# A fused Swin block in which q and k are made from a transposed input without gaps, v from a copy with gaps, and the stages stand in another order

## The edit

hT_hi and hT_lo become 97 x 392 without gaps, and so do q and k. Two new ScalarE stages copy both into tiles with gaps (hT_hi_apart, hT_lo_apart), from which v is made; v's first pair waits for both copies. All five engines get a new order of stages, and the pipeline starts two steps ahead instead of three. The diff, cut to its core, with TensorE's order in full (the orders on the other engines are left out; on ScalarE lo_apart(s + 1) and hi_apart(s + 1) stand near the end of the step):

```diff
-AHEAD, BEHIND = 3, 3
+AHEAD, BEHIND = 2, 3
...
-        hT_hi = sb("hT_hi", [AUG, PAIRS, 2, PAD], F32R)
-        hT_lo = sb("hT_lo", [AUG, PAIRS, 2, PAD], F32R)
+        hT_hi = sb("hT_hi", [AUG, BTOK], F32R)
+        hT_lo = sb("hT_lo", [AUG, BTOK], F32R)
+
+        hT_hi_apart = sb("hT_hi_apart", [AUG, PAIRS, 2, PAD], F32R)
+        hT_lo_apart = sb("hT_lo_apart", [AUG, PAIRS, 2, PAD], F32R)
...
-        q_sb = sb("q_sb", [128, 2, CH, PAIRS, 2, EVEN])
-        k_sb = sb("k_sb", [128, 2, CH, PAIRS, 2, EVEN])
+        q_sb = sb("q_sb", [128, 2, CH, BTOK])
+        k_sb = sb("k_sb", [128, 2, CH, BTOK])
...
                 eng.wait_ge(hT_made, b.count(1, 1))
-                eng.activation(hT_hi[0:DIM, :, :, 0:TOK].rearrange("p a w i -> p (a w) i"),
-                               qk_ps[0:DIM, 0:BTOK].rearrange("p (n i) -> p n i", i=TOK), ACT.Copy).then_inc(hT_hi_ready, 1)
+                eng.activation(hT_hi[0:DIM, :], qk_ps[0:DIM, 0:BTOK], ACT.Copy).then_inc(hT_hi_ready, 1)
+
+            def set_apart(dst, src, ready):
+                eng.activation(dst[0:DIM, :, :, 0:TOK].rearrange("p a w i -> p (a w) i"),
+                               src[0:DIM, :].rearrange("p (n i) -> p n i", i=TOK), ACT.Copy).then_inc(ready, 1)
+
+            @stage
+            def hi_apart(b):
+
+                eng.wait_ge(hT_hi_ready, b.count(1, 1))
+
+                if some(n := b.count(PAIRS)):
+                    eng.wait_ge(v_made, n)
+                set_apart(hT_hi_apart, hT_hi, hi_apart_ready)
+
+            @stage
+            def lo_apart(b):
+
+                eng.wait_ge(hT_ready, b.count(1, 1))
+
+                if some(n := b.count(PAIRS)):
+                    eng.wait_ge(v_made, n)
+                set_apart(hT_lo_apart, hT_lo, lo_apart_ready)
...
                 eng.wait_ge(hT_hi_ready, b.count(1, 1))
-                lo, hi = [t[0:DIM, :, :, 0:TOK].rearrange("p a w i -> p (a w) i") for t in (hT_lo, hT_hi)]
-                eng.tensor_tensor(lo, qk_ps[0:DIM, 0:BTOK].rearrange("p (n i) -> p n i", i=TOK), hi.bitcast(F32),
-                                  ALU.subtract).then_inc(hT_ready, 1)
+                if some(n := b.count(1)):
+                    eng.wait_ge(lo_apart_ready, n)
+                eng.tensor_tensor(hT_lo[0:DIM, :], qk_ps[0:DIM, 0:BTOK], hT_hi[0:DIM, :].bitcast(F32), ALU.subtract)\
+                   .then_inc(hT_ready, 1)
...
-                three_passes(qk_ps[:, 0:PAIRS * 2 * EVEN].rearrange("p (n i) -> p n i", i=EVEN),
-                             (wqkv_hi[:, cols], wqkv_lo[:, cols]),
-                             [t[:, :, :, 0:EVEN].rearrange("p a w i -> p (a w) i") for t in (hT_hi, hT_lo)])\
+                three_passes(qk_ps[:, 0:BTOK], (wqkv_hi[:, cols], wqkv_lo[:, cols]), (hT_hi[:, :], hT_lo[:, :]))\
                     .then_inc(qk_made, 1)
 
             @stage
             def v_pair(b, p):
 
+                if p == 0:
+                    eng.wait_ge(hi_apart_ready, b.count(1, 1))
+                    eng.wait_ge(lo_apart_ready, b.count(1, 1))
 
...
-                three_passes(v_ps[:, 0:INNER], [t[:, p].rearrange("p w i -> p (w i)") for t in (hT_hi, hT_lo)],
+                three_passes(v_ps[:, 0:INNER], [t[:, p].rearrange("p w i -> p (w i)") for t in (hT_hi_apart, hT_lo_apart)],
...
             def step(s):
+                scores(s - 1, 2)
+                probs_times_v(s - 2, 3)
+                qk_chunk(s, 0)
+                transpose_probs(s - 1, 0, 0)
                 up_chunk(s - 3, 2)
                 qk_chunk(s, 1)
-                transpose_probs(s - 1, 1, 0)
+                transpose_probs(s - 1, 0, 1)
+                project(s - 2, 3)
+                qk_chunk(s, 2)
                 probs_times_v(s - 1, 0)
                 scores(s - 1, 3)
-                qk_chunk(s, 2)
-                project(s - 1, 0)
-                h2T_block(s - 2)
-                transpose_probs(s - 1, 1, 1)
                 qk_chunk(s, 3)
                 down_block(s - 3)
                 qk_chunk(s, 4)
+                h2T_block(s - 2)
+                transpose_probs(s - 1, 1, 0)
+                project(s - 1, 0)
+                qk_chunk(s, 5)
+                transpose_probs(s - 1, 1, 1)
                 v_pair(s, 0)
-                up_chunk(s - 2, 0)
-                qk_chunk(s, 5)
-                v_pair(s, 1)
-                transpose_probs(s - 1, 2, 0)
-                probs_times_v(s - 1, 1)
                 if s.is_block(0):
                     pos_and_w1_row()
                 scores(s, 0)
-                v_pair(s, 2)
+                probs_times_v(s - 1, 1)
+                transpose_probs(s - 1, 2, 0)
+                v_pair(s, 1)
+                up_chunk(s - 2, 0)
                 transpose_probs(s - 1, 2, 1)
                 project(s - 1, 1)
+                v_pair(s, 2)
                 scores(s, 1)
                 probs_times_v(s - 1, 2)
                 transpose_probs(s - 1, 3, 0)
                 v_pair(s, 3)
                 up_chunk(s - 2, 1)
-                project(s - 1, 2)
                 transpose_probs(s - 1, 3, 1)
                 hT_block(s + 1)
-                scores(s, 2)
-                probs_times_v(s - 1, 3)
-                transpose_probs(s, 0, 0)
-                qk_chunk(s + 1, 0)
-                project(s - 1, 3)
-                transpose_probs(s, 0, 1)
+                project(s - 1, 2)
 
```

More of the change, by code:

```diff
@@ L27 @@
 SPAN = PAD + TOK
-EVEN = TOK + 1
 LN_EPS = 1e-5
@@ L195, in build_swin_block @@
         hT_made, hT_hi_ready, hT_ready = sem("hT_made"), sem("hT_hi_ready"), sem("hT_ready")
+        hi_apart_ready, lo_apart_ready = sem("hi_apart_ready"), sem("lo_apart_ready")
         h2T_made, h2T_hi_ready, h2T_ready = sem("h2T_made"), sem("h2T_hi_ready"), sem("h2T_ready")
@@ L272, in step @@
             def step(s):
-                load(s + 3)
-                if (s + 3).is_block(0):
+                load(s + 2)
+                if (s + 2).is_block(0):
                     load_rest(eng)
-                store(s - 2)
+                store(s - 3)
             run_steps(eng, step)
@@ L287, in _ @@
             eng.memset(minus_half[:, :], -0.5).then_inc(zeroed, 1)
-            eng.memset(hT_lo[:, :, :, :].bitcast(F32), 0.0).then_inc(zeroed, 1)
-            eng.memset(hT_hi[:, :, :, :].bitcast(F32), 1.0).then_inc(zeroed, 1)
+            eng.memset(hT_lo[:, :].bitcast(F32), 0.0).then_inc(zeroed, 1)
+            eng.memset(hT_hi[:, :].bitcast(F32), 1.0).then_inc(zeroed, 1)
+            eng.memset(hT_lo_apart[:, :, :, :].bitcast(F32), 0.0).then_inc(zeroed, 1)
+            eng.memset(hT_hi_apart[:, :, :, :].bitcast(F32), 1.0).then_inc(zeroed, 1)
             def fill_rest():
@@ L387, in step @@
             def step(s):
-                bias_x1(s - 2)
+                rstd_2(s - 2)
+                scale_2(s - 2)
+                divide(s - 1, 1)
+                bias_x(s - 1)
+                subtract_max(s - 1, 3)
+                divide(s - 1, 2)
+                center_1(s + 1)
+                rstd_1(s + 1)
                 if s.is_block(0):
@@ L391, in step @@
                 subtract_max(s, 0)
+                divide(s - 1, 3)
                 scale_1(s + 1)
+                divide(s, 0)
                 subtract_max(s, 1)
-                divide(s, 0)
-                center_1(s + 2)
-                divide(s, 1)
+                bias_x1(s - 2)
+                subtract_max(s, 2)
                 center_2(s - 1)
[L398 to L405, removed]
             run_steps(eng, step)
@@ L445, in take_qk @@
                 if c < CH:
-                    eng.activation(q_sb[:, b.ring(2), c].rearrange("p a w i -> p (a w i)"), qk_ps[:, 0:PAIRS * 2 * EVEN],
+                    eng.activation(q_sb[:, b.ring(2), c], qk_ps[:, 0:BTOK],
                                    ACT.Copy, scale=QK_SCALE).then_inc(qk_ready, 1)
                 else:
-                    eng.activation(k_sb[:, b.ring(2), c - CH].rearrange("p a w i -> p (a w i)"),
-                                   qk_ps[:, 0:PAIRS * 2 * EVEN], ACT.Copy).then_inc(qk_ready, 1)
+                    eng.activation(k_sb[:, b.ring(2), c - CH], qk_ps[:, 0:BTOK], ACT.Copy).then_inc(qk_ready, 1)
             @stage
@@ L499, in step @@
             def step(s):
+                take_qk(s, 4)
+                if (s - 2).is_block(0):
+                    w1_upper()
+                h2T_upper(s - 2)
+                take_pT(s - 1, 1, 0)
+                take_qk(s, 5)
+                take_pT(s - 1, 1, 1)
+                take_v(s, 0)
+                exponential(s - 1, 3)
+                take_pT(s - 1, 2, 0)
+                take_oT(s - 1, 1)
                 take_v(s, 1)
-                take_oT(s - 1, 1)
-                take_pT(s - 1, 2, 0)
+                square(s - 2, 0)
                 take_pT(s - 1, 2, 1)
                 tanh(s - 2, 0)
+                exponential(s, 0)
                 take_v(s, 2)
+                take_pT(s - 1, 3, 0)
                 take_oT(s - 1, 2)
-                exponential(s, 0)
```

(62 more changed lines are left out.)

## The program it belongs to

```python
x = x + _window_attention(_ln(x, ln1_g, ln1_b), w_qkv, pos_emb, w_out, b_out)
h = _ln(x, ln2_g, ln2_b)
h = gelu(h @ w_mlp1 + b_mlp1) @ w_mlp2 + b_mlp2
return x + h
# _window_attention: shifted 7x7 windows, 12 heads of 32
q, k, v = split(x @ w_qkv)                                # 96 -> 3 x 384
dots = einsum('bhwid,bhwjd->bhwij', q, k) * 32 ** -0.5    # 49 x 49 per head and window
dots = dots + pos_emb[rel] + masks
attn = softmax(dots)
out = einsum('bhwij,bhwjd->bhwid', attn, v) @ w_out + b_out
```

## The kernel as it stood

| what | before |
|---|---|
| median of three runs | 2703.84 us (2702.24 to 2711.01) |
| profiled execution, its span | 2707.13 us, 2705.3 us |
| TensorE matmul, busy | 2653.5 us (98%) |
| TensorE weight load, busy | 2495.4 us (92%) |
| VectorE, busy | 2184.5 us (81%) |
| GpSimd, busy | 2113.1 us (78%) |
| ScalarE, busy | 1906.6 us (70%) |
| TensorE clock granted, mean | 0.991 of full speed |
| TensorE idle, first 40 us and last 25.3 us | 19.1 us and 13.0 us |

### One profiled run, no edit

How to read it: one execution, slowest core, us unless ns; L and a number is a source line. 1 busy time by engine, 2 the same in 40 slices (tenths; PEclk the granted TensorE clock), 3 DMA queues, 4 the chain that set the end, 5 groups by cost and what they waited for, 6 DMA issues and landing times.

```text
span 2705.3 us, 146144 instructions
## 1 busy us (share of the span) xinstructions
PE 2653.5 (98%) x64394; PEld 2495.4 (92%) x64394; DVE 2184.5 (81%) x6028; ACT 1906.6 (70%) x4357; POOL 2113.1 (78%) x2059
## 2 busy tenths in 40 slices
PE   6999999999999999999999999999999999999997
PEld 5999999999999999999999999999999999999996
DVE  4788888887888888788878888888888888888885
ACT  3677777777777777767777777777777777777774
POOL 5777878787778778777877787887888788788773
PEclk9999999999999999999999999999999999999997
DMA  1000000000000000000000000000000000000000
GB/s 31 14 19 17 19 19 17 18 18 19 17 19 19 17 17 19 19 17 17 19 19 17 17 19 19 17 19 19 17 19 19 17 19 17 19 17 19 19 15 11
DMA packets 31705, 49.13 MB, mean 18 GB/s; under 512 B 5554, under 2 KB 30980, under 8 KB 31076
## 3 DMA queue, kind: packets, MB, share of 16 engines
q1 hardware_dynamic: 30740, 39.34, 4.9%
q10 hardware_dynamic: 336, 0.44, 0.1%
HBM read 20.51 MB, written 19.27 MB: 15 GB/s over the span
## 4 chain that ended last, share of the span: by engine, by line
PE 97%; DVE 1%; issue 1%; POOL 1%; SPq 0%; ACT 0%; DMA 0%; DVEq 0%; ACTq 0%; POOLq 0%
PE qk_ps L802 18%; PE pT_ps L913 13%; PE s_ps L899 13%; PE o_ps L931 12%; PE v_ps L802 11%; PE up_ps L880 10%; PE o_ps L944 10%; PE up_ps L802 8%; PE v_ps L852 2%; PE qk_ps L812 2%; POOL s_sb L376 0%; SPq L238 0%; DMA x_in<-in_x 0%; DVE s_sb L634 0%; POOL probs L383 0%
## 5 line engine op out<-in xcount | busy, mean ns | idle before, releaser
L383 POOL TENSOR_TENSOR probs<-s_sb,s_rec 113x588 f32<-113x588 f32 x512 | 602.4, 1177 | 417.0 <-DVE s_rec L655 404.4
L376 POOL TENSOR_TENSOR s_sb<-s_sb,s_max 113x588 f32<-113x588 f32 x512 | 601.1, 1174 | 80.4 <-DVE s_max L642 66.6
L472 ACT ACTIVATE pT<-pT_ps 113x294 f32<-113x294 f32 x1024 | 424.1, 414 | 220.4 <-PE pT_ps L913 220.2
L913 PE MATMUL pT_ps<-ident,probs 113*113 113x113 f32 x3072 | 501.6, 272 | 3.2 <-issue 1.2
L634 DVE TENSOR_TENSOR s_sb<-s_ps,bias_sb 113x588 f32<-113x588 f32 x512 | 389.1, 760 | 92.9 <-PE s_ps L899 92.7
L463 ACT ACTIVATE s_sb<-s_sb 113x588 f32<-113x588 f32 x512 | 352.4, 688 | 131.4 <-POOL s_sb L376 131.2
L913 PEld LDWEIGHTS pT_ps<-ident,probs 113*113 113x113 f32 x3072 | 415.9, 178 | 23.9 <-POOL probs L383 2.3
L648 DVE TENSOR_REDUCE s_sum<-s_sb 113x12 f32<-113x588 f32 x512 | 391.1, 764 | 27.2 <-ACT s_sb L463 21.4
L642 DVE TENSOR_REDUCE s_max<-s_sb 113x12 f32<-113x588 f32 x512 | 388.9, 760 | 8.8
L899 PE MATMUL s_ps<-k_sb,q_sb 32*49 32x49 f32 x24576 | 392.2, 207 | 0.3 <-DVE s_sb L634 0.3
L708 DVE SCALAR_TENSOR_TENSOR h_arg<-h_arg,up_ps 128x392 f32<-128x392 f32 x384 | 206.9, 539 | 216.1 <-ACT h_arg L491 216.1
(11 more groups left out here) (74 smaller groups left out, 5368.0 us busy)
## 6 DMA issues: line engine op xcount, KB each, us to landing
x_in<-in_x SPq DMA_DIRECT2D x128, 147.0 KB
out<-x SPq DMA_DIRECT2D x128, 147.0 KB
wqkv_raw<-in_w_qkv ACTq DMA_DIRECT2D x1, 432.0 KB, 5.3
w_raw<-in_w_mlp SPq DMA_DIRECT2D x2, 144.0 KB
bias_sb<-in_mask SPq DMA_DIRECT2D x1, 173.0 KB
wout_sb<-in_w_out SPq DMA_DIRECT2D x1, 144.0 KB
pos_sb<-in_pos_emb SPq DMA_DIRECT2D x7, 1.3 KB
ident<-in_identity SPq DMA_DIRECT2D x1, 64.0 KB, 2.3
```

Source lines behind the costliest of these rows:

```text
L376: eng.tensor_tensor(at, at, s_max[:, p].unsqueeze(2).broadcast_to([SPAN, HEADS, TOK]), ALU.subtract).then_inc(shifted, 1)
L383: eng.tensor_tensor(probs[:, p].rearrange("q h w j -> q (h w) j")[:, :, 0:TOK], s_sb[:, p].rearrange("q b c (w j) -> q (b c w) j", w=2), s ...
L472: eng.activation(pT[:, p % 2, CH * half:CH * half + CH].rearrange("q c h i -> q (c h) i"), pT_ps[0:SPAN, 0:CH * 128].rearrange("q (c i) -> ...
L913: last = eng.transpose(pT_ps[0:SPAN, 128 * j:128 * j + SPAN], probs[:, p, CH * half + j].rearrange("q w j -> q (w j)")[:, 0:SPAN], ident[0 ...
```

## On the chip

The kernel needs nearly the same time, 0.41% less.

The kernel after took 2691.47 us (median of seven runs, 2690.55 to 2694.18), the kernel before, run beside it, 2702.49 us (seven runs). The ratio is 0.9959, with a 95% interval of 0.9946 to 0.9972: faster by 0.3% to 0.5%.

What follows compares the result with a forecast made beforehand. The prediction took TensorE to bound the kernel, its chain running through it for 97% of the span. Terms: 2704 - 17 (narrower passes) + 12 (order) - 8 (ends) = 2691 us, range 2664 to 2724 us.

Steps and rivals of the forecast that it cites:

- Eight columns less give 17 us: q and k passes on TensorE: 392 columns in place of 400 save 17 us (18 by mean durations, 15 by starts).
- The copies hide: Two added ScalarE copies a block cost nothing: ScalarE is 70% busy and v's first pair comes long after them.
- Three more breaks between float32r and float32 stages cost 12 us, as two thirds come back: TensorE's order: ten float32r runs a block for seven cost 38 us, two thirds won back, about 12 us lost.
- The ends give 8 us: The ends of the whole execution, outside the steady blocks, may give some 8 us.
- the stages in the middle follow each other nearly without a wait: TensorE mid-run: its stages run nearly without a wait, so its own stream and new waits decide the time.
- The strongest way to the other side: Breaks cost full 38 us, or one tighter hand-over waits 0.3 us a block; near 2725 us; slower had chance 0.20.

## Review

### Why the prediction came out right, and which of its steps did not

**The total.** Forecast were 2691 us, within 2664 to 2724; measured were 2691.47. Its terms were off by more than that: the loss by the order was put at half its size, the gain at the ends was a third of the forecast, and a gain of some 20 us was missing. They cancel, so that the number came out to 1 us is luck; the layout's share, the way and the rough size were reasoned.

**The main cause.** The whole measured gain is the layout's. With the new order alone, in the old layout, the kernel took 2707.7 us, 1.0001 times the kernel before; with the narrower passes in addition, 2691.5 us. (The kernel before itself took 2708.5 us beside the one and 2702.5 beside the other, so this difference of 16 us is loose by some 6; the blocks of the two traces, 20.61 and 20.48 us, give 17.) The order is even in itself because two things of about 20 us stand against each other in it: it removes pauses in which TensorE waits for its next instructions (20 us in the profile before), and its stream of matmuls is longer (23 us).

TensorE's time in one block, start of a stage to start of the next, summed by kind over a block, from the means between 200 and 2600 us with pauses left out (ns):

```
                        old order,   old order,   new order,   new order,
                        400 columns  392 columns  400 columns  392 columns
q and k passes               3779         3599         4010         3846
v passes                     2298         2289         2625         2613
up passes                    1701         1686         1711         1688
down product                 2022         2022         2059         2100
transposed probabilities     2506         2505         2289         2289
transposes of h               770          772          676          676
projection                   2160         2160         2049         2074
scores, products with v      5193         5195         5196         5197
sum                         20429        20228        20615        20483
```

**"Eight columns less give 17 us": right in kind, mis-sized by order.** In the old order, both without pauses, the narrower passes took the kernel from 2690.7 to 2664.7 us, 26 us; nearly all of it is the q and k passes (180 ns a block, 30 ns a chunk). The forecast took 20 ns a chunk, read from a chunk within a run of float32r passes; one that stands alone among float32 stages saves 0.03 to 0.04 us. Whether the gaps add to the eight columns there was not separated. In the new order the passes of q and k give 164 ns, but the down product and the projection take back 66 ns, so that a block gains 0.13 us and the kernel some 17 us: the forecast's size, but by two effects that it didn't have.

**"The copies hide": right.** The two new ScalarE stages take 0.53 us each, and the old order with them, at places of no special choice, got the full gain.

**"Three more breaks between float32r and float32 stages cost 12 us, as two thirds come back": mis-sized.** From old order to new (400 columns, no pauses) the passes of q, k, v and up lose 568 ns a block, and transposes and projection win back 422: three quarters of a sum that was larger than the 300 ns I started from (three breaks of 0.1 us). With 37 ns on the down product 0.18 us a block remain, 0.18 x 128 = 23 us, not 12. The starting sum was too small because it counted runs and not what stands around them: a pass among scores or products with v costs more than one among transposes (in the run of the order alone a q or k chunk took 0.76 us ahead of a product with v, 0.64 ahead of transposes), and the new order puts more there (two v pairs and one q or k chunk now come directly ahead of scores or a product with v, where only transposes and projections did). The Trainium skill, "TensorEngine Tiling (Array Packing)", Key Properties, says that a change of tiling mode drains TensorE; the trace is in line with it: a third of the transposed probabilities takes 0.39 us ahead of a product with v and 0.30 ahead of a projection, though no run separates a drain from the rest of that step.

**"The ends give 8 us": wrong.** They gave 2.8 us of the 16.6 us between the two spans. The other gain wasn't at the ends but in the middle, where I took the idle times to be too small to matter.

**Missing: the pauses.** In the kernel before many of the first 76 blocks stood still for 0.1 to 0.7 us, nearly always inside a product with v, 20.2 us in all between the mean and the median of the blocks ((20.591 - 20.433) x 128). It is TensorE's instruction stream: all 63 pauses inside a stage lie on one spot in every 256 instructions, and each ended 1.2 to 1.6 us after the latest packet of instructions had landed. With one more wait per block and 39 small matmuls ahead of block 0, and the same order and layout, all but three vanished and the kernel took 2690.7 us in place of 2708.5; with 48 small matmuls they came in most blocks (94 pauses), and it took 2722.2 us. The waits of the kernel before do name it ("issue", 9.5 us in 33 times), but 9.5 us is half of it: where modelled ends of matmuls overlap the pause, it isn't counted as idle. The step that failed was to take it that the stages in the middle follow each other nearly without a wait, so that nothing there was left to win. The Trainium skill, "Runtime: NRT & Kernel Launch", Instruction fetch mechanics, says that each engine's instructions are refilled in blocks of 16 KiB, 256 instructions, and that crossing one is mostly hidden. The size agrees (8.39 MB in 512 packets, and the step of 256); hidden it is in the kernel after, not in the kernel before.

**The strongest way to the other side** was a lost 38 us from the breaks or from a hand-over. More than half of it is real: 23 us from the stream, in which a hand-over that got tight has its part. The down product waits for VectorE's last GELU factor in nearly every block, as TensorE's weight loads of the kernel after show (busy us, mean ns, idle before, releaser; the kernel before had 7.4 us idle there, the new order alone 23.6):

```profile
L909 PEld LDWEIGHTS up_ps<-w_sb,gT 128*98 128x98 f32 x3072 | 279.3, 168 | 31.0 <-DVE gT L747 30.8
```

Most of it is hidden behind the matmul under way; the product itself is longer by 0.08 us a block, 10 us in all, of which 0.04 us came with the order and the rest with the new layout in it.

What the order does to the pauses can be estimated from the traces. Ahead of these dense stretches a packet of instructions lands some 2 us after the end of the piece before, sooner in some blocks and later in others, and the pauses ended 1.2 to 1.6 us after that; so a piece of 256 instructions that needs 3.0 us is through too early in most blocks, and one of 4.05 us, the shortest in the new order, seldom or never. With the pieces ending at two places of the new order, one of them just this shortest piece, the kernel didn't pause (2691.5 and 2695.9 us). What stays open: what sets the time at which a packet is fetched, and what passes in the 1.2 us after it has landed. Other places of the new order were not run.

### What to carry to other kernels

Compare the mean of a steady step with its median before summing durations: a difference is time that no stage owns, and a stage that stops halfway with "issue" as the reason is to be placed on the program's instruction count (here modulo 256) before anything is reordered. When a change bundles a layout with a new order, price each against the old of the other: here the layout alone, in the old order and with the pieces well placed, took 0.9838 times the kernel before, the kernel with both 0.9959 times. Where instructions are fetched in pieces, read from the trace how fast the densest 256 in a row go by: 2.95 us in the order that paused, 4.05 us in the one that didn't. The price of breaking up a run of matmuls depends on what stands next to the break, so it is to be summed by neighbours and not by the number of runs.

### What the runs showed of the hardware that was not expected

Where every 256th instruction of a list falls in the work counts. The same work in the same order took 2690.7 or 2722.2 us, depending on 36 instructions in a prologue. A block of 1023 instructions lets the ends of the pieces wander through the block, so that the kernel before paused in many of its first 76 blocks and in none after; one of 1024 pins them, for better or worse. The pauses lasted 0.1 to 0.8 us and came in stretches in which scores and products with v follow closely: 2 x 48 matmuls and their weight loads in 1.3 us. Each ended 1.2 to 1.6 us after the latest packet of the queue that loads TensorE's instructions had landed.
